# A graph layer with a gated update: the source product made in the first part and loaded as two parts, edges ranked in two streams, gamma and beta in PSUM

## Chip, cores and metric

One core of one Trainium2 chip. The metric is the device time of one execution in microseconds; the figure quoted is the median of three runs.

## The reference

There are 50,000 nodes with 256 features and 75,000 edges (25,000 random ones and one loop per node). The outer step adds the layer's output to x and normalises each row.

```
h    = concat(x[src], x[dst])                 # 75,000 x 512
msg  = silu(h @ W1.T + b1) @ W2.T + b2
agg  = segment_sum(msg, src) / (count + 1e-8)
gi   = agg @ w_ih.T + b_ih ;  gh = x @ w_hh.T + b_hh
r, z = sigmoid(gi_rz + gh_rz)
n    = tanh(gi_n + r * gh_n)
new  = (1 - z) * n + z * x
y    = gamma * (new - mean) / sqrt(var + 1e-5) + beta
out  = layernorm(x + y)
```

## The kernel before

Nodes are taken in 391 tiles of 128 rows. W1 is cut into a half for the source (w1a) and one for the destination (w1b), so an edge's argument is a[src] + b[dst], with a = x @ w1a and b = x @ w1b + b1. Each fp32 product is made of three products of fp32r parts (high by high, high by low, low by high), 6 matmuls for 256 output columns: a helper writes the high part with ScalarE and the low part (value less high part) with VectorE.

**First part** (blocks of MT = 4 tiles, up to MP = 3 pairs of edge columns in each; `macro_steps` unrolls them). For each tile TensorE transposes x (L381), ScalarE writes `xt_high` (L457), VectorE `xt_low` (L524), TensorE makes b in a bank that ScalarE filled with b1 (L391, L466), and ScalarE copies it out to `rows` (L473), which SP stores to `xb_rows` in DRAM (L354). Beside it the edges are sorted into a table by their source's tile. The edges lie in 586 columns of 128. For each column VectorE makes a one-hot matrix of the tiles (L509); TensorE adds up counts in two banks with the matrices `tri`, `rest` and `ones16` (L397, six matmuls for a pair of columns); VectorE reads each edge's rank out of the bank (L517); for a block it makes indices `rank << 9 | tile` (L539); and GpSimd copies them (L581) and scatters the column's edges into the table by indirect DMA, one for each column (L583). At the end TensorE multiplies W2 by w_ih (L446), and the number of rounds is worked out: each round of the table holds 128 edges of each tile, and a branch with two rounds is taken where no tile has more than 256.

**Second part** (one loop, each engine with its own list of stages for different tiles). For each tile c TensorE does, in this order:

```
run(pe, ((0, spread_sources), (-1, transpose_mean), (0, hidden_gates), (-1, input_gates), (1, source_product), (0, sum_messages),
         (2, transposes), (0, hidden_candidate)), -2, NT + 1)
```

The first number is the tile's distance from c. `source_product` makes a of tile c + 1 (L872 with `sb_w1a`), ScalarE and VectorE cut it into `ah` and `al` (L1008, L1083), and `spread_sources` (L906, L907) multiplies these by a selection matrix so that each edge has its source's a. VectorE adds the gathered b rows (`got`, fetched by GpSimd, L1220) to give `pre` (L1055), ScalarE applies silu twice (L974, L977), GpSimd takes the low part of the messages (`message_low`, L1233), and `sum_messages` (L917, L918) adds them up by source. ScalarE scales the sum, TensorE transposes it (L926), ScalarE and VectorE cut it (`mh` L961, `ml` L1041), and `input_gates` (L932, L934, L872 with `sb_wc`) finishes the gates. After it come `trz` (L984), `reset_gate` (L1071), `candidate_input` (L1078), `candidate` (L1002), on GpSimd `differ` (L1227), then `gated_difference` (L1088), `new_state` (L1094), the norms, `centred_gamma` (L1129), `add_beta` (L1136) and `residual` (L1144). `hidden_candidate` (L896, L872) writes half of the bank `b_n` and waits until `candidate_input` of the tile before has read it:

```
pe.wait_ge(S["cand_in_done"], XS * u + c)
```

All L872 matmuls come from one helper, `split_product`.

Of the kernel before, what the change touches and what calls it, by code (L numbers as in the profile page):

```python
# [25 lines left out]
F32 = mybir.dt.float32  # L26
# [15 lines left out]
TW = 1 << ES  # L42
ROUND = P * TW
# [15 lines left out]
GROUP = 3  # L59
LO = 8  # L60
# [5 lines left out]
def build(nc, x, src, dst, W1, b1, W2, b2, w_ih, w_hh, b_ih, b_hh, gamma, beta, out):  # L66
    ctx = ExitStack()
    with ctx:
# [31 lines left out]
        rounds_i = sb("rounds_i", [P, 1], I32)  # L100

# [51 lines left out]
        with ExitStack() as tmp:  # L153
# [19 lines left out]
            with nc.Block() as block:  # L173
# [81 lines left out]
                def _(dve):  # L255
# [17 lines left out]
                    nc.vector.tensor_copy(tile_f[:, :], tile_i[:, :])  # L273
                    dve.wait_ge(prep, 2)
# [11 lines left out]
        high2_done = sem("high2_done")  # L286
        low2_done = sem("low2_done")
# [17 lines left out]
        with ExitStack() as tmp:  # L305
# [9 lines left out]
            rounds_f = tb("rounds_f", [P, 1], F32)  # L315
            rounds_t = tb("rounds_t", [P, 1], I32)
            xt_high = tb("xt_high", [P, 2, KC, P], F32R)
            xt_low = tb("xt_low", [P, 2, KC, P], F32R)
            rows = tb("rows", [P, 2, MT, D], F32)

            rank_bank = banks[0:2]
            xt_bank = banks[2:4]
            row_bank = banks[4:6]
            wc_bank = (banks[6], banks[7], banks[2])
# [22 lines left out]
            with nc.Block() as block:  # L347
                @block.sync
                def _(sp):
                    def store(u, c):  # L350
                        rows_out, np_, nq = node_rows(xb_rows, u, c)

                        sp.wait_ge(row_evac, 2 * MT * u + (MT * c + tiles_of(c)))
                        sp.dma_start(rows_out, rows[0:np_, c % 2, 0:nq, :]).then_inc(row_stored[c % 2], 16)  # L354

# [12 lines left out]
                    sp.wait_ge(row_stored[1], 16 * (MACROS // 2))  # L368

# [3 lines left out]
                def _(pe):  # L373
# [10 lines left out]
                    def product(u, c, q):  # L384
# [9 lines left out]
                        last.then_inc(rowmm_done, 1)  # L394

# [927 lines left out]
```

## Time and profile before

| what | value |
|---|---|
| median of three runs | 3592.36 us (3591.85 to 3597.19) |
| profiled execution, time | 3598.29 us |
| profiled execution, span of its instructions | 3596.6 us |
| TensorE busy | 3464.2 us (96%) |
| VectorE busy | 3199.6 us (89%) |
| GpSimd busy | 2647.2 us (74%) |
| ScalarE busy | 2216.7 us (62%) |
| moved by DMA | 312.60 MB, mean 87 GB/s |

The span runs from the first instruction to the last. "Busy" is the time in which an engine had an instruction of its own in work; waits aren't in it. The first part ends at about 812 us, so shares of the whole span mix two stages with different limits, and each has to be read by itself. In the rows below PE is TensorE, PEld its weight loads, DVE VectorE, ACT ScalarE, POOL GpSimd and SPq the queue on SyncE.

### The profile page before, as it was taken

The page shows a single profiled execution, that of the slowest core. Times are in us where ns is not written, and L with a number is a line of the kernel's source. Part 1 is how long each engine was busy: PE and PEld are TensorE (multiplying, and loading weights), DVE is VectorE, ACT ScalarE, POOL GpSimd, SP SyncE. Part 2 cuts the span into 40 slices and gives each one's busy share as a digit, 9 for nine tenths or more (in the row PEclk, how much of TensorE's full clock was granted, in tenths as well). Part 3 has the DMA queues.
Part 4 walks back from the last instruction along what each step waited for, and adds up shares of the span by engine and source line. Part 5 has one row for each costly group of instructions (what it writes and reads, how often), then busy time and mean ns, then how long its engine had stood idle before and what let it go on. Part 6 is the DMA issues. An engine that isn't in the chain of part 4 may idle for free.

```text
span 3596.6 us, 90585 instructions
## 1 busy us (share of the span) xinstructions
PE 3464.2 (96%) x23720; PEld 3071.5 (85%) x23721; DVE 3199.6 (89%) x10586; ACT 2216.7 (62%) x5589; POOL 2647.2 (74%) x3189
## 2 busy tenths in 40 slices
PE   6999999988999999999999999999999999999998
PEld 5777777767999999999999999999999999999997
DVE  6888888776999999999999999999999999999998
ACT  3555555545666666666666666666666666666665
POOL 4777777775777777777777777777777777777775
PEclk9999999998999999999999999999999999999999
DMA  4333333332222222222222222222222222222221
GB/s 130 136 135 135 135 135 135 134 112 70 76 76 73 73 76 76 74 75 73 76 76 74 72 76 76 74 73 74 76 75 74 73 75 76 74 74 73 76 76 55
DMA packets 200734, 312.60 MB, mean 87 GB/s; under 512 B 47542, under 2 KB 149718, under 8 KB 200696
## 3 DMA queue, kind: packets, MB, share of 16 engines
q1 hardware_dynamic: 144408, 209.29, 17.3%
q0 software_dynamic: 56288, 102.89, 10.2%
q8 instruction: 14, 0.23, 0.0%
q14 instruction: 24, 0.20, 0.0%
HBM read 208.78 MB, written 103.22 MB: 87 GB/s over the span
## 4 chain that ended last, share of the span: by engine, by line
PE 76%; DVE 1%; issue 0%; POOL 0%; ACT 0%; DMA 0%; SPq 0%; DVEq 0%; POOLq 0%; ACTq 0%
PE bank L872 53%; PE bank L926 4%; PE bank L918 3%; PE bank L917 3%; PE bank L906 3%; PE bank L932 2%; PE bank L907 2%; PE bank L861 2%; PE bank L896 2%; PE bank L934 1%; PE bank L863 1%; DVE sb_pre L1055 0%; DVE sb_xn L1094 0%; DVE sb_stats L1099 0%; DVE sb_cand_in L1078 0%
## 5 line engine op out<-in xcount | busy, mean ns | idle before, releaser
L1220 POOL DMA_INDIRECT sb_got<-xb_rows,sb_slot x782 | 777.3, 994 | 196.2 <-issue 193.1
L1233 POOL TENSOR_TENSOR sb_msg_l<-sb_msg,sb_msg_h 128x512 fp32r<-128x512 f32 x391 | 572.5, 1464 | 217.5 <-ACT sb_msg L977 209.4
L872 PE MATMUL bank<-sb_whh,sb_xh 128*128 128x512 f32 (+1 forms) x3128 | 706.2, 348 | 0.0
L583 POOL DMA_INDIRECT edge_table<-sb_pay,sb_index x586 | 577.2, 985 | 165.3 <-issue 116.9
L872 PE MATMUL bank<-sb_wc,sb_mh 128*128 128x512 f32 (+1 forms) x3128 | 679.4, 340 | 0.0
L872 PEld LDWEIGHTS bank<-sb_wc,sb_mh 128*128 128x128 f32 x3128 | 509.2, 189 | 72.7
L872 PEld LDWEIGHTS bank<-sb_whh,sb_xh 128*128 128x128 f32 x3128 | 477.6, 190 | 35.4
L872 PE MATMUL bank<-sb_wc,sb_ml 128*128 128x512 f32 (+1 forms) x1564 | 399.6, 336 | 0.0
L961 ACT ACTIVATE sb_mh<-bank 128x384 fp32r<-128x384 f32 x391 | 192.4, 492 | 334.9 <-PE bank L926 334.9
L872 PE MATMUL bank<-sb_whh,sb_xl 128*128 128x512 f32 (+1 forms) x1564 | 396.7, 335 | 0.0
L1008 ACT ACTIVATE sb_ah<-bank 128x256 fp32r<-128x256 f32 x391 | 150.2, 384 | 366.8 <-PE bank L872 366.8
L391 PE MATMUL bank<-sb_w1b,sb_xt_high 128*128 128x256 f32 x1564 | 298.4, 312 | 57.0 <-DVE sb_xt_low L524 56.9
L1227 POOL TENSOR_TENSOR sb_diff<-sb_xs,sb_cand 128x256 f32<-128x256 f32 x391 | 290.0, 742 | 70.8 <-ACT sb_cand L1002 70.2
L391 PEld LDWEIGHTS bank<-sb_w1b,sb_xt_high 128*128 128x128 f32 x1564 | 225.8, 189 | 98.8 <-DVE sb_xt_low L524 78.9
L1253 POOL TENSOR_TENSOR sb_rstd<-sb_arg,sb_columns 128x2 f32<-128x2 f32 (+1 forms) x393 | 284.6, 724 | 30.7
L473 ACT ACTIVATE sb_rows<-bank 128x256 f32<-128x256 f32 x391 | 149.2, 382 | 255.8 <-PE bank L391 254.6
L517 DVE CUSTOM_DVE_ANT_0 sb_scratch<-bank,sb_onehot 128x392 f16<-128x392 f32 x586 | 305.0, 557 | 0.3 <-PE bank L397 0.3
L1136 DVE TENSOR_TENSOR sb_xbeta<-sb_xs,sb_beta_b 128x256 f32<-128x256 f32 x391 | 304.1, 778 | 0.1
L872 PEld LDWEIGHTS bank<-sb_wc,sb_ml 128*128 128x128 f32 x1564 | 266.7, 188 | 33.9
L872 PEld LDWEIGHTS bank<-sb_whh,sb_xl 128*128 128x128 f32 x1564 | 265.3, 188 | 35.2
L1013 ACT ACTIVATE sb_mean<-bank,sb_inv 128x256 f32<-128x256 f32 x391 | 186.1, 476 | 173.4 <-DVE sb_inv L1118 172.9
L1055 DVE TENSOR_TENSOR sb_pre<-bank,sb_got 128x512 f32<-128x512 f32 x391 | 270.5, 692 | 19.2 <-PE bank L907 3.0
(145 smaller groups left out, 9817.8 us busy)
## 6 DMA issues: line engine op xcount, KB each, us to landing
sb_xs<-in_x_dram SPq DMA_DIRECT2D x390, 128.0 KB, 2.0
out_dram<-sb_out_sb SPq DMA_DIRECT2D x390, 128.0 KB, 1.7
sb_x<-in_x_dram SPq DMA_DIRECT2D x97, 512.0 KB
xb_rows<-sb_rows SPq DMA_DIRECT2D x97, 512.0 KB
sb_got<-xb_rows,sb_slot POOLq DMA_INDIRECT x782, 2.9
edge_table<-sb_pay,sb_index POOLq DMA_INDIRECT x586
sb_whh_raw<-in_L_gnn_w_hh_dram SPq DMA_DIRECT2D x1, 768.0 KB, 12.5
sb_wih_raw<-in_L_gnn_w_ih_dram SPq DMA_DIRECT2D x1, 768.0 KB, 14.1
```

The costliest lines, as they stand in the source:

```text
L391: last = nc.tensor.matmul(row_bank[q % 2][:, 0:D], xt[:, q % 2, d, :], w[:, d, :], start=False, stop=(n == 5), skip_group_check=True)
L517: nc.vector.tensor_tensor_reduce(out=scratch[:, half, :], in0=rank_bank[half][:, 0:NW], in1=onehot[:, q, half, :], scale=1.0, scalar=0.0, ...
L583: pool.indirect_dma_start(table, bass.IndirectOffsetOnAxis(ap=index[:, c % 2, n:n + 1], axis=0), pay[:, c % 2, n:n + 1], None, bounds_chec ...
L872: mm = nc.tensor.matmul(bank, left(k), right[:, k, a:z], start=first and n == 0, stop=last and n == 5)
L961: nc.scalar.activation(mh[:, c % 2, :], b_mean[:, 0:3 * P], ACT.Copy).then_inc(S["mh_done"], 1)
L1013: nc.scalar.activation(mean[:, c % 2, 0:D], b_sum[:, 0:D], ACT.Copy, scale=inv[:, 1, c % 2:c % 2 + 1]).then_inc(S["mean_ready"], 1)
L1055: nc.vector.tensor_tensor(pre[:, c % 2, :], b_pre[:, :], got[:, c % 3, :], ALU.add).then_inc(S["pre_ready"], 1)
L1136: nc.vector.tensor_tensor(xbeta[:, c % 3, :], xs[:, c % XS, :], beta_b[:, :], ALU.add).then_inc(S["xbeta_done"], 1)
L1220: pool.indirect_dma_start(got[:, c % 3, r * D:(r + 1) * D], None, xb_rows, bass.IndirectOffsetOnAxis(ap=slot[:, (c // GROUP) % 2, r, c % G ...
L1227: nc.gpsimd.tensor_tensor(diff[:, c % 2, :], xs[:, c % XS, :], cand[:, c % 2, :], ALU.subtract).then_inc(S["diff_done"], 1)
L1233: nc.gpsimd.tensor_tensor(msg_l[:, c % 2, :, :], msg[:, :, :], msg_h[:, c % 2, :, 0:D].bitcast(F32), ALU.subtract).then_inc(S["msg_l_done" ...
L1253: nc.gpsimd.tensor_tensor(rstd[:, c % 3, k], arg[:, c % 3, k], columns[:, 0:2][:, k], ALU.pow).then_inc(S["rstd_done"], 1)
```

## The change

The product with w1a moves from the second part to the first. There TensorE makes it for each tile right behind the product with w1b, into a bank of its own (`a_bank`); ScalarE writes its high part and VectorE its low part into `parts`, and SP stores both to a new DRAM tensor `xa_rows` (2 KB for each node). In the second part `source_product`, `source_high` and `source_low` are gone, and SP loads the two parts of a tile (`load_parts`, two tiles ahead, three buffers).

The ranks are kept in two streams: even edge columns are counted in bank 0, odd ones in bank 1, each by itself, with four matmuls for a pair of columns in place of six. An odd column's edges get the bit 512 in the tile's number, and the index is `rank << 10 | tile`, so the streams take turns in the table's rows. The number of rounds follows from twice the larger of the two counts.

ScalarE copies gamma and beta to the PSUM bank that has become free, and `centred_gamma` and `add_beta` read them there.

```diff
+        xa_rows = nc.dram_tensor("xa_rows", [N, 2, D], F32, kind="Internal").ap()
...
+                        parts_out, np_, nq = node_rows(xa_rows.rearrange("n h d -> n (h d)"), u, c)
+                        sp.wait_ge(al2_done, 2 * MT * u + (MT * c + tiles_of(c)))
+                        sp.dma_start(parts_out, parts[0:np_, c % 2, 0:nq, :, :].rearrange("p q h d -> p q (h d)").bitcast(F32)).then_inc(a_stored[c % 2], 16)
...
                         last.then_inc(rowmm_done, 1)
+                        if k >= 2:
+                            pe.wait_ge(al2_done, 2 * MT * u + (k - 1))
+                        n = 0
+                        for xt, w in ((xt_high, w1a[0]), (xt_high, w1a[1]), (xt_low, w1a[0])):
+                            for d in range(KC):
+                                last = nc.tensor.matmul(a_bank[q % 2][:, 0:D], xt[:, q % 2, d, :], w[:, d, :], start=(n == 0), stop=(n == 5))
+                                n += 1
+                        last.then_inc(amm_done, 1)
...
-                        if not first:
-                            pe.wait_ge(rank_read[0], 2 * MP * u + g)
-                            count(0, rest, q - 1, 0)
-                            count(0, ones16, q - 1, 1)
-                        pe.wait_ge(onehot_ready, 2 * MP * u + (g + 1))
-                        count(0, tri, q, 0, first, True).then_inc(rank_mm[0], 1)
-                        if not first:
-                            pe.wait_ge(rank_read[1], 2 * MP * u + g)
-                            count(1, rest, q - 1, 1)
-                        count(1, ones16, q, 0, first)
-                        count(1, tri, q, 1, False, True).then_inc(rank_mm[1], 1)
+                        for half in range(2):
+                            if first:
+                                pe.wait_ge(onehot_ready, 1)
+                            else:
+                                pe.wait_ge(rank_read[half], 2 * MP * u + g)
+                                count(half, rest, q - 1, half)
+                                pe.wait_ge(onehot_ready, 2 * MP * u + (g + 1))
+                            count(half, tri, q, half, first, True).then_inc(rank_mm[half], 1)
...
+                    def source_high(u, c, q):
+                        k = MT * c + q
+                        act.wait_ge(amm_done, 2 * MT * u + (k + 1))
+                        if q == 0 and c >= 2:
+                            act.wait_ge(a_stored[c % 2], 16 * u + 16 * (c // 2))
+                        nc.scalar.activation(parts[:, c % 2, q, 0, :], a_bank[q % 2][:, 0:D], ACT.Copy).then_inc(ah2_done, 1)
...
+                    def source_low(u, c, q):
+                        k = MT * c + q
+                        dve.wait_ge(ah2_done, 2 * MT * u + (k + 1))
+                        nc.vector.tensor_tensor(parts[:, c % 2, q, 1, :], a_bank[q % 2][:, 0:D], parts[:, c % 2, q, 0, :].bitcast(F32),
+                                                ALU.subtract).then_inc(al2_done, 1)
...
                                 read_ranks(u, c, q)
+                            if q >= 1:
+                                source_low(u, c, q - 1)
+                            elif c >= 1:
+                                source_low(u, c - 1, MT - 1)
...
+                    nc.scalar.activation(gamma_p, gamma_b[:, :], ACT.Copy)
+                    nc.scalar.activation(beta_p, beta_b[:, :], ACT.Copy)
...
+                    def load_parts(u, c):
+                        if c >= AS:
+                            sp.wait_ge(S["pre_done"], XS * u + (c - AS + 1))
+                        sp.dma_start(part[0:rows_of(c), c % AS, :, :].rearrange("p h d -> p (h d)").bitcast(F32),
+                                     tile_rows(xa_rows.rearrange("n h d -> n (h d)"), u, c)).then_inc(a_loaded[c % AS], 16)
...
-                        run(sp, ((LOAD, load), (STORE, store)), -LOAD, NT - STORE)
+                        run(sp, ((LOAD, load), (LOAD_PARTS, load_parts), (STORE, store)), -LOAD, NT - STORE)
...
-                        pe.wait_ge(S["a_ready"], XS * u + (c + 1))
+                        pe.wait_ge(a_loaded[c % AS], 16 * (XS // AS) * u + 16 * (c // AS + 1))
...
-                        run(pe, ((0, spread_sources), (-1, transpose_mean), (0, hidden_gates), (-1, input_gates), (1, source_product), (0, sum_messages),
+                        run(pe, ((0, spread_sources), (-1, transpose_mean), (0, hidden_gates), (-1, input_gates), (0, sum_messages),
                                  (2, transposes), (0, hidden_candidate)), -2, NT + 1)
...
-                        nc.vector.tensor_tensor(xbeta[:, c % 3, :], xs[:, c % XS, :], beta_b[:, :], ALU.add).then_inc(S["xbeta_done"], 1)
+                        nc.vector.tensor_tensor(xbeta[:, c % 3, :], xs[:, c % XS, :], beta_p, ALU.add).then_inc(S["xbeta_done"], 1)
```

## Rows read from the trace of the kernel before

**Rows 1.** By stretch: us; busy PE, PEld, DVE, ACT, POOL; clock, DMA share, GB/s.

```profile
100.00:790.00 690.00, 626.74 (x4422) 489.60 (x4420) 555.19 (x2121) 349.80 (x1152) 540.70 (x621) 1.00 0.39 134
1000.00:3500.00 2500.00, 2499.08 (x17065) 2286.30 (x17064) 2333.10 (x7465) 1652.52 (x3910) 1859.43 (x2251) 1.00 0.25 75
```

**Rows 2.** Timeline of GpSimd, first part: start, duration, instruction, [idle before <- releaser].

```profile
403.95 0.22 POOL L581 COPY sb_index_all<-sb_index 128x6 int32 x1
...
411.76 0.20 POOL L581 COPY sb_index_all<-sb_index 128x6 int32 x1
```

**Rows 3.** Timeline of TensorE, start and middle of the first part.

```profile
38.03 0.38 PE L381 MATMUL bank<-sb_ident,sb_x 128*128 128x128 f32 x2
...
43.52 0.38 PE L381 MATMUL bank<-sb_ident,sb_x 128*128 128x128 f32 x2
...
44.45 0.38 PE L381 MATMUL bank<-sb_ident,sb_x 128*128 128x128 f32 x2
...
403.16 0.38 PE L381 MATMUL bank<-sb_ident,sb_x 128*128 128x128 f32 x2
...
405.08 0.38 PE L381 MATMUL bank<-sb_ident,sb_x 128*128 128x128 f32 x2
```

**Rows 4.** Timeline of the end of the first part.

```profile
797.69 5.34 PE L446 MATMUL bank<-sb_wih_t,sb_w_raw 128*128 128x256 f32 x24
...
806.26 0.97 POOL L583 DMA_INDIRECT edge_table<-sb_pay,sb_index  x1 [0.30 <-issue]
812.71 0.82 SPq L676 DMA_DIRECT2D sb_raw<-edge_table  x2
```

**Rows 5.** Timeline of TensorE in the second part.

```profile
2007.57 0.40 PE L872 MATMUL bank<-sb_wc,sb_ml 128*128 128x256 f32 x2
2007.69 0.54 PEld L872 LDWEIGHTS bank<-sb_w1a,sb_xh 128*128 128x128 f32 x4
...
2008.40 0.19 PEld L917 LDWEIGHTS bank<-sb_msg_h,sb_sel 128*128 128x128 f32 x1
...
2009.30 0.36 PE L896 MATMUL bank<-sb_hn_bias,sb_ones 128*128 128x256 f32 x1
...
2014.60 0.40 PE L872 MATMUL bank<-sb_wc,sb_ml 128*128 128x256 f32 x2
```

**Rows 6.** Timeline of VectorE and GpSimd in the second part.

```profile
2009.34 0.41 DVE L1083 TENSOR_TENSOR sb_al<-bank,sb_ah 128x256 fp32r<-128x256 f32 x1
...
2009.48 0.74 POOL L1227 TENSOR_TENSOR sb_diff<-sb_xs,sb_cand 128x256 f32<-128x256 f32 x1 [0.17 <-ACT sb_cand L1002]
...
2009.74 0.75 DVE L1136 TENSOR_TENSOR sb_xbeta<-sb_xs,sb_beta_b 128x256 f32<-128x256 f32 x1
...
2013.34 1.49 POOL L1233 TENSOR_TENSOR sb_msg_l<-sb_msg,sb_msg_h 128x512 fp32r<-128x512 f32 x1 [0.29 <-ACT sb_msg L977]
2013.36 0.42 DVE L1094 SCALAR_TENSOR_TENSOR sb_xn<-sb_zd,sb_cand 128x256 f32<-128x256 f32 x1
```

**Rows 7.** Timeline of the last tiles.

```profile
3574.33 1.19 POOL L1233 TENSOR_TENSOR sb_msg_l<-sb_msg,sb_msg_h 128x512 fp32r<-128x512 f32 x1 [2.55 <-ACT sb_msg L977]
3574.43 1.37 DVE L1094 SCALAR_TENSOR_TENSOR sb_xn<-sb_zd,sb_cand 128x256 f32<-128x256 f32 x1
...
3577.22 0.42 DVE L1078 SCALAR_TENSOR_TENSOR sb_cand_in<-sb_u_sb,bank 128x256 f32<-128x256 f32 x1
...
3577.69 0.39 PE L896 MATMUL bank<-sb_hn_bias,sb_ones 128*128 128x256 f32 x1 [0.84 <-DVE sb_cand_in L1078]
...
3582.47 0.40 PE L872 MATMUL bank<-sb_wc,sb_ml 128*128 128x256 f32 x2
...
3582.98 0.42 DVE L1071 SCALAR_TENSOR_TENSOR sb_u_sb<-sb_trz,bank 128x256 f32<-128x256 f32 x1 [0.44 <-PE bank L872]
3583.43 0.42 DVE L1078 SCALAR_TENSOR_TENSOR sb_cand_in<-sb_u_sb,bank 128x256 f32<-128x256 f32 x1
3583.77 0.42 DVE L1136 TENSOR_TENSOR sb_xbeta<-sb_xs,sb_beta_b 128x256 f32<-128x256 f32 x1
```

More of the change, by code:

```diff
@@ L42 @@
 TW = 1 << ES
+RS = ES + 1
 ROUND = P * TW
@@ L59 @@
 GROUP = 3
+AS = 3
 LO = 8
@@ L286, in build @@
         high2_done = sem("high2_done")
+        amm_done = sem("amm_done")
+        ah2_done = sem("ah2_done")
+        al2_done = sem("al2_done")
+        a_stored = [sem(f"a_stored{n}") for n in range(2)]
         low2_done = sem("low2_done")
@@ L319, in build @@
             rows = tb("rows", [P, 2, MT, D], F32)
+            parts = tb("parts", [P, 2, MT, 2, D], F32R)
             rank_bank = banks[0:2]
@@ L433, in _ @@
                     product(0, MACROS - 1, LAST_MT - 1)
-                    pe.wait_ge(rank_read[0], PAIRS)
-                    count(0, rest, LAST_MP - 1, 0)
-                    count(0, ones16, LAST_MP - 1, 1, False, True).then_inc(counts_done, 1)
+                    for half in range(2):
+                        pe.wait_ge(rank_read[half], PAIRS)
+                        last = count(half, rest, LAST_MP - 1, half, False, True)
+                    last.then_inc(counts_done, 1)
                     pe.wait_ge(late_loaded, 64)
+                    pe.wait_ge(al2_done, NT)
                     for n, bank in enumerate(wc_bank):
-                        if n == 2:
-                            pe.wait_ge(low2_done, NT)
                         for half in range(2):
@@ L617, in build @@
             xl = tb("xl", [P, 2, KC, P], F32R)
-            ah = tb("ah", [P, 2, D], F32R)
-            al = tb("al", [P, 2, D], F32R)
+            part = tb("part", [P, AS, 2, D], F32R)
             pre = tb("pre", [P, 2, FAST * D], F32)
@@ L765, in build @@
             x_loaded = [sem(f"x_loaded{n}") for n in range(XS)]
+            a_loaded = [sem(f"a_loaded{n}") for n in range(AS)]
             gathered = [sem(f"gathered{n}") for n in range(3)]
@@ L844, in _ @@
                     with sp.If(rounds["SP"] <= FAST):
-                        run(sp, ((LOAD, load), (STORE, store)), -LOAD, NT - STORE)
+                        run(sp, ((LOAD, load), (LOAD_PARTS, load_parts), (STORE, store)), -LOAD, NT - STORE)
                     with sp.Else():
-                        in_turn(sp, (load, further, store), further)
+                        in_turn(sp, (load, load_parts, further, store), further)
                     for n in range(3):
@@ L905, in spread_sources @@
                         for r in range(FAST):
-                            nc.tensor.matmul(b_pre[:, r * D:(r + 1) * D], sel_t[:, c % 3, r * P:(r + 1) * P], ah[:, c % 2, :], start=True, stop=False)
-                            last = nc.tensor.matmul(b_pre[:, r * D:(r + 1) * D], sel_t[:, c % 3, r * P:(r + 1) * P], al[:, c % 2, :], start=False, stop=True)
+                            nc.tensor.matmul(b_pre[:, r * D:(r + 1) * D], sel_t[:, c % 3, r * P:(r + 1) * P], part[:, c % AS, 0, :], start=True, stop=False)
+                            last = nc.tensor.matmul(b_pre[:, r * D:(r + 1) * D], sel_t[:, c % 3, r * P:(r + 1) * P], part[:, c % AS, 1, :], start=False, stop=True)
                         last.then_inc(S["pre_done"], 1)
@@ L940, in further @@
                         pe.wait_ge(S["m_selt_copied"], q + 1)
-                        nc.tensor.matmul(b_pre[:, 0:D], m_sel_t[:, :], ah[:, c % 2, :], start=True, stop=False)
-                        nc.tensor.matmul(b_pre[:, 0:D], m_sel_t[:, :], al[:, c % 2, :], start=False, stop=True).then_inc(S["m_spread"], 1)
+                        nc.tensor.matmul(b_pre[:, 0:D], m_sel_t[:, :], part[:, c % AS, 0, :], start=True, stop=False)
+                        nc.tensor.matmul(b_pre[:, 0:D], m_sel_t[:, :], part[:, c % AS, 1, :], start=False, stop=True).then_inc(S["m_spread"], 1)
                         pe.wait_ge(S["m_low_done"], q + 1)
```

77 lines of the change are left out of this document (40 added, 37 removed).

## The prediction

> **What bounds the kernel now.** I read the busy shares first, then the timeline of each part, then its ends. The reader is to see that the two parts have different bounds [rows 1]: in the second part TensorE is busy for 2499 of 2500 us, in the first for 627 of 690 (0.91), both at full granted clock (1.00, the 2.4 GHz level).
>
> First part: the bound is GpSimd's queue. A block of four tiles takes 411.76 - 403.95 = 7.81 us from one copy of the indices to the next [rows 2], and six scatters of 0.97 us with an issue gap of 0.30 [rows 4] fill it. TensorE needs less. A tile with counts takes 405.08 - 403.16 = 1.92 us, one without 44.45 - 43.52 = 0.93 us [rows 3], so three of the first and one of the second make 6.69 us, and 1.1 us of each block is slack.
>
> Second part: one tile every 7.03 us, from the end of the input gates at 2007.57 + 0.40 = 2007.97 to 2014.60 + 0.40 = 2015.00 [rows 5]. Call that end T. TensorE has no gap there, so every column taken away counts until something else is late.
>
> **First part, step by step.** The source product adds six matmuls of 256 columns to each tile. In the second part the same six take 2008.40 - 2007.69 = 0.71 us [rows 5]. A pair of edge columns needs four counting matmuls in place of six: one is (1.92 - 0.93) / 6 = 0.165 us, so a pair saves 0.33 us and keeps 0.66. A tile without counts becomes 0.93 + 0.71 = 1.64 us, and 391 tiles and 293 pairs make 391 x 1.64 + 293 x 0.66 = 835 us from the first tile at 38 us: TensorE would end at 873. A block is 3 x 2.30 + 1.64 = 8.54 us, more than GpSimd's 7.81, so the bound moves from GpSimd to TensorE and the 1.1 us of slack pay for only a part of the product.
>
> After that comes GpSimd's rest. The last block (three tiles, two pairs: 3 x 1.64 + 2 x 0.66 = 6.2 us) starts at 866.4; the scatters of the block before it run 7.8 us from there, then a copy and four scatters, 5.3 us: 879.5. TensorE's product of the weights (5.34 us) and its evacuation end by then too. Now the last scatter ends at 807.2 and the next block of code starts at 812.71, 5.5 us later [rows 4]; so it would start at 885.0, that is **+72 us**.
>
> Beside it on VectorE: 555 us of 690 is 6.3 us per block [rows 1]; four subtractions at 0.41 us [rows 6] make 8.0 of 8.54. That is nearly full and has a chain: evacuation on ScalarE after the product, subtraction, then the next one-hots and counts read. Walking one tile, the second half of the counts is read about 0.15 us before TensorE asks for it. I add **5 us** for slips and keep 0 to 55 as bounds (nothing, or a block at 9.1 us). ScalarE is busy 0.51 of the time and gets 4 x 0.38 us: hidden by its idle time. The DMA engines are at 0.39 with 134 GB/s [rows 1]. The parts add 1 MB to the 1 MB of a block, so 2.1 MB in 8.54 us is 245 GB/s, a share of 0.7 at the same cost per byte; SP waits for the last subtraction before it issues the store, and behind it stands the next load of x, which is needed a whole block later. Hidden. Three small operations on VectorE at the end lie under the weights' product.
>
> The two streams leave the table as full as before: the largest tile has 219 edges now, and in the inputs the largest stream of a tile has 118, so twice that is 236, under 256. The kernel stays in its two-round branch.
>
> **Second part, step by step.** TensorE loses 0.71 us per tile: the floor is 6.32. The removed product stood between T and two things that need a while after T, and served as their cover.
>
> The first is the hidden candidate's product. It writes the bank that VectorE reads for the candidate's input, so it waits for that. Now it starts at 2009.30, T + 1.33 [rows 5]; without the product TensorE is there at T + 0.62. The shortest chain from T stands at the end of the trace, where VectorE was waiting: the gate's operation starts 3582.98 - (3582.47 + 0.40) = 0.11 us after T, and the candidate's input 3583.43 - 3582.98 = 0.45 after that; from its start at 3577.22 to the matmul at 3577.69 it is 0.47 [rows 7]. The sum is 0.11 + 0.45 + 0.47 = 1.03; with the spacing of 0.42 to 0.45 that these two operations show I take 1.01. So of 0.71 us a gap of about 0.39 opens, and 1.33 - 1.01 = **0.32 us per tile** is left. The bounds are 0.2 (another wait behind it, see below) and 0.54 (only the second chain counts).
>
> The second is the sum of messages. The low part of the messages ends at 2013.34 + 1.49 = 2014.83 [rows 6], and TensorE would come for it where the source product's weights load now, 2007.69 + 7.03 = 2014.72. With a semaphore that is a wait of 0.17 us, but it lies ahead of the wait of the candidate's product and inside it: a message that ends up to T + 0.04 costs nothing more.
>
> GpSimd is busy for 1859 of 2500 us, 5.23 us per tile [rows 1], of a period of 6.71; with its issue gaps it is 6.0. Every third tile it also copies slots, 0.4 us. It fits, with little left in that tile.
>
> Gamma and beta. Adding beta takes 0.75 us at 2009.74, while GpSimd's difference runs from 2009.48 to 2010.22 [rows 6]; with GpSimd idle the same instruction takes 0.42 us [rows 7]. So 0.33 us of it are a wait for GpSimd. Gamma's multiplication likewise ends late. An operation with one operand in PSUM and one in SBUF takes 0.41 beside GpSimd [rows 6], and I take that. VectorE gains 0.33 + 0.2 us, and 0.34 for the subtraction that is gone, about 0.9 us of a 7.03 us tile. None of it is on the path: VectorE would be free for the gate's operation at T - 0.07 and waits until T + 0.11. The residual, still SBUF with SBUF, will meet the difference in beta's place and wait until it ends, about T + 2.25; the sum that follows is due at T + 2.5. I cost this edit at nothing; with the source product kept it would be nothing as well, since TensorE has no gap now.
>
> The Trainium skill, page "SBUF — State Buffer", section "SBUF: two separate sides", says that VectorE and GpSimd share a pair of ports under an exclusive lock: a VectorE operation with two SBUF inputs and a GpSimd operation block each other, and whichever starts first keeps the pair to its end. By it the two edits are worth what the rows give, and nothing in time while the path is elsewhere; but where GpSimd came first at the new state the kernel would be at 3842, the third rival below. The rows of beta agree with it.
>
> The new load (256 KB per tile, on SP's queue between the load of x and the store) is issued two tiles ahead; the 13 us of these hide it, and 0.25 of the DMA engines' time is taken now [rows 1]. The first spreading of sources waits for a load and not for a product and two evacuations: **-3 us**, once.
>
> **Sum.** 3598.3 (the profiled execution) + 72 + 5 - 391 x 0.32 (125) - 3 = 3547. The median of the runs shown is 5.9 us below the profiled execution: **3541 us**.
>
> **Rivals.**
> 1. First part slower than its TensorE work. For it: VectorE at 8.0 of 8.54 and the short chain. Against it: all waits have their cause a tile earlier. At 9.1 us per block 55 us more: 3596. Chance 0.14.
> 2. The second part is held by the messages alone (6.49 per tile). For it: the 0.11 from T is read off few tiles. 391 x 0.54 = 211 in place of 125: 3455. Chance 0.07.
> 3. The order between GpSimd and VectorE flips at the new state. For it: the messages' subtraction starts at 2013.34 and the new state at 2013.36, and VectorE wins (0.42; GpSimd takes 1.49) [rows 6]; at the end, with GpSimd 0.10 ahead, it is the other way round: 1.37 against 1.19 [rows 7]. Then VectorE is 0.95 late, the gate's operation comes at T + 0.88 in place of T + 0.11, and each tile takes 0.77 more: 391 x 0.77 = 301, 3842, slower than before. It decides from 0.06 us or so, and cancels the gain where some 67 tiles flip. Against it: both operations hang on the same evacuation of the mean, and their distance shouldn't change. Chance 0.10.
> 4. GpSimd's slot tile or another wait takes 0.1 to 0.2 of the 0.32: 3580 to 3619. Chance 0.08.
> 5. The added product is hidden in the first part as before: 3541 - 77 = 3464. The count of TensorE's work speaks against it (8.54 against 7.81). Chance 0.03.
>
> **Numbers.** The forecast itself has 0.58, with a range of its own of 3505 to 3575. The range of 3475 to 3605 takes in the first and most of the fourth rival, and leaves out the second, third and fifth, 0.2 together. About 0.2% (7 us) is what a measurement can tell from no change. Faster: 0.58 + 0.07 + 0.03 and half of the first and the fourth, less a little, 0.77; same 0.07; slower, the third and the tails of the first and fourth, 0.16.
>
> **What would show it.** In the first part, blocks at 8.5 us and a full TensorE, with GpSimd idle; the next block of code at about 885 to 890 us. In the second, tiles at 6.7 us, with TensorE idle some 0.4 us ahead of the candidate's product, released by the candidate's input; beta at 0.42, the residual longer than now; the new state still at 0.42. I am wrong if the new state takes 1.37, if a block takes over 9 us, or if no gap opens at the candidate's product.

## The result and the profile after

The changed kernel takes **3639.49 us** (median of three runs, 3638.42 to 3639.78) beside 3592.36: ratio 1.0126, 95% interval 1.0103 to 1.0149, so it is slower by 1.3%. I had forecast 3541 us and faster. Its profiled execution took 3639.49 us with a span of 3637.8, 41.2 us more than the span before. In this profile the execution is no longer than the median; before it was 5.9 us longer, and I had carried that over. The three runs before are 3591.85, 3592.36 and 3597.19 us, and the medians of the same kernel beside the experiments are 3592.05 to 3598.04, so two kernels of different experiments can't be told apart below some 6 us; the ratios, each to the kernel before beside it, can be set side by side.

The view by stretch, with the same columns as [rows 1]:

```profile
100.00:790.00 690.00, 683.75 (x5306) 609.99 (x5305) 591.26 (x2184) 422.45 (x1326) 473.27 (x546) 1.00 0.66 237
1000.00:3500.00 2500.00, 2439.85 (x15265) 2127.13 (x15264) 2299.85 (x7272) 1557.61 (x3637) 1892.71 (x2301) 1.00 0.37 115
```

The bound of the first part has moved from GpSimd (540.70 us before) to TensorE, which is now busy for 684 of 690 us. In the second part TensorE now has idle time, 60 of 2500 us. The granted clock is 1.00 in both stretches, and the DMA share is 0.66 with 237 GB/s, near the 0.7 and 245 GB/s of the prediction.

The timeline at the boundary, which answers to [rows 4], and the first spreading of sources:

```profile
914.90 0.37 SPq L724 DMA_DIRECT2D sb_raw<-edge_table  x1
...
929.40 0.58 PE L957 MATMUL bank<-sb_part,sb_sel_t 128*128 128x256 f32 x1 [0.94 <-DMA sb_part<-xa_rows]
```

This splits the result. The second block of code starts at 914.90 in place of 812.71: **+102.2 us** where I had +77. What follows takes 3637.8 - 914.9 = 2722.9 us in place of 3596.6 - 812.7 = 2783.9: **-61 us** where I had -128. So 25 us were missed in the first part and 67 in the second, and both have to be found. With the 5.9 us from above they are the 98 us between 3541 and 3639.

**First part.** The timeline of TensorE and VectorE over one block, TensorE's transposes (L399) beside those of [rows 3]:

```profile
399.34 0.38 PE L399 MATMUL bank<-sb_ident,sb_x 128*128 128x128 f32 x2
...
399.95 0.42 DVE L562 TENSOR_TENSOR sb_parts<-bank,sb_parts 128x256 fp32r<-128x256 f32 x1 [0.82 <-ACT sb_parts L502]
...
400.30 0.17 DVE L577 SCALAR_TENSOR_TENSOR sb_index<-sb_rank_i,sb_tile_i 128x6 int32<-128x6 int32 x1
...
400.92 0.55 DVE L541 TENSOR_SCALAR sb_onehot<-sb_tiles,sb_tile_f 128x392 f16<-128x392 f16 x2 [0.46 <-issue]
...
401.64 0.38 PE L399 MATMUL bank<-sb_ident,sb_x 128*128 128x128 f32 x2
...
402.34 0.34 PE L423 MATMUL bank<-sb_onehot,sb_rest 128*128 128x392 f16 x1 [0.32 <-DVE sb_rank L549]
...
404.59 0.38 PE L399 MATMUL bank<-sb_ident,sb_x 128*128 128x128 f32 x2
...
406.89 0.39 PE L399 MATMUL bank<-sb_ident,sb_x 128*128 128x128 f32 x2
...
408.53 0.38 PE L399 MATMUL bank<-sb_ident,sb_x 128*128 128x128 f32 x2
```

From one transpose to the next it is 2.30, 2.95, 2.30 and 1.64 us. Three of the four are the forecast's, to the hundredth. The tile that follows the block's turn is too long: 2.95 here, then 2.57, 2.51 and 2.42 in the next three blocks, where the loop's code has no branch back. The rows say why: VectorE stands for 0.82 us waiting for ScalarE's high part before `source_low` (L562), and behind it in its list are the index, the next one-hots and the reading of the counts, for which TensorE then waits (402.34). Four blocks take 35.4 us, 8.85 each, in place of 8.54.

**Second part.** TensorE and VectorE around the hand-over, beside [rows 5 to 7]:

```profile
2006.93 0.40 PE L927 MATMUL bank<-sb_wc,sb_ml 128*128 128x256 f32 x2
...
2007.43 0.42 DVE L1115 SCALAR_TENSOR_TENSOR sb_u_sb<-sb_trz,bank 128x256 f32<-128x256 f32 x1
...
2007.89 0.42 DVE L1122 SCALAR_TENSOR_TENSOR sb_cand_in<-sb_u_sb,bank 128x256 f32<-128x256 f32 x1
...
2008.46 0.36 PE L947 MATMUL bank<-sb_hn_bias,sb_ones 128*128 128x256 f32 x1 [0.16 <-DVE sb_cand_in L1122]
2008.56 0.42 DVE L1176 TENSOR_TENSOR sb_xbeta<-sb_xs,bank 128x256 f32<-128x256 f32 x1
2008.84 0.74 POOL L1267 TENSOR_TENSOR sb_diff<-sb_xs,sb_cand 128x256 f32<-128x256 f32 x1 [0.34 <-ACT sb_cand L1053]
2008.90 0.96 DVE L1184 SCALAR_TENSOR_TENSOR sb_o_sb<-sb_g_sb,sb_rstd,sb_xbeta 128x256 f32<-128x256 f32 x1
...
2012.53 1.48 POOL L1273 TENSOR_TENSOR sb_msg_l<-sb_msg,sb_msg_h 128x512 fp32r<-128x512 f32 x1 [0.52 <-ACT sb_msg L1028]
2012.54 0.42 DVE L1134 SCALAR_TENSOR_TENSOR sb_xn<-sb_zd,sb_cand 128x256 f32<-128x256 f32 x1
...
2013.79 0.40 PE L927 MATMUL bank<-sb_wc,sb_ml 128*128 128x256 f32 x2
```

T, the end of the input gates' products, is 2007.33; the gate's operation starts at T + 0.10 and the candidate's input 0.46 later, as forecast. But the candidate's product starts at 2008.46, T + 1.13 and not T + 1.01: it is 0.15 us behind the end of the candidate's input (2008.31), where it was 0.05 at the end of the trace before. Its own list from there to the last product of the gates is longer too: 5.344 us as a mean over 18 tiles, against 5.300. Then 0.40 + 1.13 + 5.344 = 6.87 us, which is the time from one tile to the next (mean of 13 or 14 tiles at four places, 6.871 to 6.873; before 7.025 to 7.028). The row puts TensorE's idle time ahead of the product at 0.16 us, where I had forecast some 0.4. Forecast: 0.40 + 1.01 + 5.30 = 6.71. The step to explain is 0.12 for the hand-over and 0.044 for the list, 391 x 0.164 = 64 of the 67 us.

Beta takes 0.42, as forecast. The residual is held in its place (0.96) and ends at T + 2.53, where I had 2.25; it is off the path all the same. The new state takes 0.42 beside a GpSimd whose recorded start is 0.01 us *ahead* of it, and in the whole trace it takes over 0.8 us in 2 of 391 tiles (before in 1): rival 3 didn't come.

### The profile page after: what moved, and what is told of

Read it like the earlier page. It is cut to its first block, busy times and chain, and to the rows that moved or that the text cites. A ratio compares the mean times of both kernels' runs of the same rounds, so it can differ in the third digit from the quotient of the medians.

```text
span 3637.8 us, 90994 instructions
## 1 busy us (share of the span) xinstructions
PE 3500.2 (96%) x23135; PEld 3064.6 (84%) x23136; DVE 3233.5 (89%) x10590; ACT 2216.4 (61%) x5591; POOL 2632.1 (72%) x3189
## 4 chain that ended last, share of the span: by engine, by line
DVE 32%; PE 29%; issue 10%; ACT 3%; DVEq 1%; DMA 0%; POOL 0%; SPq 0%; POOLq 0%
PE bank L927 15%; DVE sb_g_sb L1169 4%; DVE sb_u_sb L1115 4%; DVE sb_cand_in L1122 4%; PE bank L947 4%; DVE sb_stats L1139 4%; DVE sb_stats L1189 3%; DVE sb_xn L1134 3%; ACT sb_mh L1012 3%; PE bank L958 3%; PE bank L957 3%; PE bank L977 2%; DVE sb_pre L1099 2%; DVE sb_sel L1107 2%; DVE sb_shift L1208 2%
## 5 line engine op out<-in xcount | busy, mean ns | idle before, releaser
L1053 ACT ACTIVATE sb_cand<-sb_cand_in 128x256 f32<-128x256 f32 x391 | 163.2, 417 | 477.5 <-DVE sb_cand_in L1122 477.5
L1184 DVE SCALAR_TENSOR_TENSOR sb_o_sb<-sb_g_sb,sb_rstd,sb_xbeta 128x256 f32<-128x256 f32 x391 | 364.6, 932 | 0.1
L1035 ACT ACTIVATE sb_trz<-bank 128x512 f32<-128x512 f32 x391 | 234.2, 599 | 62.2 <-PE bank L927 55.1
L562 DVE TENSOR_TENSOR sb_parts<-bank,sb_parts 128x256 fp32r<-128x256 f32 x391 | 165.9, 424 | 113.7 <-ACT sb_parts L502 105.0
```

What stands on the lines that cost most here:

```text
L1035: nc.scalar.activation(trz[:, c % 2, :], b_rz[c % 2][:, :], ACT.Tanh, scale=0.5).then_inc(S["trz_done"], 1)
L1184: nc.vector.scalar_tensor_tensor(out=o_sb[:, c % 3, :], in0=g_sb[:, c % 2, :], scalar=rstd[:, c % 3, 0:1], in1=xbeta[:, c % 3, :], op0=ALU ...
```

## The experiments

Each was run in three rounds beside the kernel before. The edits are to the changed kernel, where nothing else is said.

**e1: the second wait.** The change gave `hidden_candidate` a wait of its own for `xl_done`, which `source_product` had held. `hidden_gates` of the same tile stands earlier in TensorE's list and has waited for it already.

```diff
                     def hidden_candidate(u, c):
-                        pe.wait_ge(S["xl_done"], XS * u + (c + 1))
                         if c >= 1:
                             pe.wait_ge(S["cand_in_done"], XS * u + c)
```

> The changed kernel, but the hidden candidate's product waits for the candidate's input alone; the wait for the low part of x, which the hidden gates' product has already made in the same step, is left out. Theory A (the second wait instruction costs the 0.10 us by which TensorE starts later than in the last tiles of the kernel before, 0.15 against 0.05 after the candidate's input): the candidate's product starts T + 1.03, a tile takes 6.77 us, the kernel 3600 us. Theory B (0.15 is what this hand-over costs in a running pipeline, whatever waits stand there): 6.87 us per tile and 3639 us.

Measured: 3616.93 us (3615.85 to 3617.28), ratio to before 1.0051 (1.0034 to 1.0068), 22.6 us less than the change. Its timeline at the hand-over:

```profile
2000.59 0.42 DVE L1121 SCALAR_TENSOR_TENSOR sb_cand_in<-sb_u_sb,bank 128x256 f32<-128x256 f32 x1
...
2001.07 0.38 PE L946 MATMUL bank<-sb_hn_bias,sb_ones 128*128 128x256 f32 x1
```

The product starts 0.06 us behind the end of its input in place of 0.15. The trace of the change shows what stood between. The line of the second wait has an instruction of its own in every tile (390 times 51 ns):

```profile
L946 PEldq EVENT_SEMAPHORE  x390: 51/51/51, 941.6 to 3618.7; - x195
```

It carries the wait for the candidate's input, which comes last, and the weight load behind it carries the wait for `xl_done`, satisfied long before. In e1 the load itself waits for the candidate's input, as in the kernel before. Whether the two waits in the other order would cost anything wasn't tried.

The tile takes 6.81 us, 0.06 less and not 0.09, as TensorE's list from there on became 0.03 us longer (5.37); why is open. Theory A had 6.77 us a tile and 3600 us: the mechanism is shown, its price was put too high. It was not the whole of the second part.

**e2: the low part one tile later.** In the first part `source_low` of a tile moves one tile back in VectorE's list, to a point where ScalarE has long finished.

```diff
-                            if q >= 1:
-                                source_low(u, c, q - 1)
+                            if q >= 2:
+                                source_low(u, c, q - 2)
                             elif c >= 1:
-                                source_low(u, c - 1, MT - 1)
+                                source_low(u, c - 1, MT - 2 + q)
```

> The changed kernel, but in the first part VectorE writes the low part of the source product one tile later, so that it doesn't stand and wait for ScalarE ahead of the next one-hots. Theory A (the 0.31 us per block over 8.54 is VectorE's chain behind that wait: every block's first tile takes 2.42 to 2.95 us in place of 2.30): most of it goes, blocks at 8.54 to 8.65, the kernel 10 to 30 us shorter, 3610 to 3630. Theory B (the excess comes from the branch back of the loop and address registers on VectorE's queue, or from the new stores): blocks stay at 8.8 us and the kernel at 3639.

Measured: 3611.31 us (3608.07 to 3612.6), ratio 1.0034 (1.0021 to 1.0046), 28 us less than the change. TensorE's transposes now:

```profile
402.43 0.38 PE L399 MATMUL bank<-sb_ident,sb_x 128*128 128x128 f32 x2
...
404.73 0.38 PE L399 MATMUL bank<-sb_ident,sb_x 128*128 128x128 f32 x2
...
406.38 0.38 PE L399 MATMUL bank<-sb_ident,sb_x 128*128 128x128 f32 x2
...
408.67 0.38 PE L399 MATMUL bank<-sb_ident,sb_x 128*128 128x128 f32 x2
...
410.97 0.38 PE L399 MATMUL bank<-sb_ident,sb_x 128*128 128x128 f32 x2
```

2.30, 1.65, 2.29, 2.30: the long tile is gone from every block (8.545 us), and 0.31 x 98 = 30 us was the price of the order in VectorE's list. The second block of code starts at 886.9, 28.0 us earlier and within the 885 to 890 of the forecast: this is the first part's miss, whole.

**e3: gamma and beta back in SBUF.** The two copies by ScalarE are dropped, and `centred_gamma` and `add_beta` read `gamma_b` and `beta_b`.

> The changed kernel with gamma and beta read from SBUF as before; all else stays. Theory A (VectorE's time there is covered): beta is back at 0.75, gamma at 0.64, the residual at 0.47, and the kernel stays at 3639 within 0.3%. Theory B (VectorE is now so near to the path that gamma's 0.2 us delay the gate's operation): up to 0.2 us per tile, 3639 to 3717.

Measured: 3647.12 us (3645.1 to 3652.29), ratio 1.0139 (1.0123 to 1.0156): 7.6 us more than the change.

```profile
2004.39 0.43 DVE L1174 TENSOR_TENSOR sb_xbeta<-sb_xs,sb_beta_b 128x256 f32<-128x256 f32 x1
2004.67 0.75 POOL L1265 TENSOR_TENSOR sb_diff<-sb_xs,sb_cand 128x256 f32<-128x256 f32 x1 [0.21 <-ACT sb_cand L1051]
2004.74 0.96 DVE L1182 SCALAR_TENSOR_TENSOR sb_o_sb<-sb_g_sb,sb_rstd,sb_xbeta 128x256 f32<-128x256 f32 x1
```

Without the subtraction `al` ahead of it, beta starts early enough to be clear of GpSimd's difference from SBUF too (0.43 in place of 0.75). The collision is in the residual (0.96) in either version, so Theory A's 0.75 for beta and 0.47 for the residual are wrong; its time, within 0.3%, holds. Only gamma changes, 0.62 against 0.48. The intervals of e3 and of the change overlap, so the 7.6 us (0.2%) aren't clear of noise: no price of the PSUM edit is shown, as the forecast had it.

**e4: a second bank for the candidate's product.** With gamma and beta in SBUF their bank is free. `b_n` becomes two banks that take turns, so that `hidden_candidate` waits for the candidate's input of two tiles before; the second wait is gone as in e1.

```diff
-                        if c >= 1:
-                            pe.wait_ge(S["cand_in_done"], XS * u + c)
-                        nc.tensor.matmul(b_n[:, D:2 * D], ones2[:, :], hn_bias[:, :], start=True, stop=False)
+                        if c >= 2:
+                            pe.wait_ge(S["cand_in_done"], XS * u + (c - 1))
+                        nc.tensor.matmul(b_n[c % 2][:, D:2 * D], ones2[:, :], hn_bias[:, :], start=True, stop=False)
```

> The changed kernel with gamma and beta in SBUF and the bank that this frees used as a second bank for the candidate, so that the hidden candidate's product waits for the candidate's input of two tiles before, not one. Theory A (that wait holds the second part): the gap ahead of the candidate's product goes; the next bound is the message chain at 6.5 to 6.6 us per tile, the kernel at 3495 to 3535 us, faster than both. Theory B (VectorE or GpSimd is the bound behind it, with gamma and beta waiting for GpSimd again): 6.75 to 6.87 us, 3590 to 3639.

Measured: 3551.29 us (3549.25 to 3552.59), ratio 0.9868 (0.9851 to 0.9884): faster than both kernels, and above Theory A's 3495 to 3535. The median tile takes 6.54 us, as that theory has it, but the mean is 6.65, because every tenth one is 0.9 us longer or more. Such a tile in the timeline:

```profile
2110.13 1.76 DVE L1104 TENSOR_SCALAR sb_sel<-sb_lane,sb_slot 128x128 f16<-128x128 f16 x2
2110.43 1.70 DVE L1131 SCALAR_TENSOR_TENSOR sb_xn<-sb_zd,sb_cand 128x256 f32<-128x256 f32 x1
2110.63 1.21 POOL L1270 TENSOR_TENSOR sb_msg_l<-sb_msg,sb_msg_h 128x512 fp32r<-128x512 f32 x1
...
2111.93 0.42 ACT L1038 ACTIVATE sb_sel<-sb_sel 128x256 fp32r<-128x256 f16 x1 [1.16 <-DVE sb_sel L1104]
```

Both of VectorE's entries (0.39 and 0.42 us in the tile before) are held until GpSimd's operation ends at 2111.84: the selects end 0.05 us behind it, the new state 0.29. GpSimd takes 1.21 us here, and 1.41 in the tile before, in which VectorE isn't held. This is the mechanism of rival 3. The new state takes over 0.8 us in 34 of 391 tiles of this kernel and in 2 of the change. The recorded starts don't tell who gets its way: here VectorE's are 0.50 and 0.20 us *ahead* of GpSimd's, and VectorE is held; in the change GpSimd's is 0.01 us ahead, and VectorE isn't.

**e5: e4 and e2 together.**

> The kernel with two banks for the candidate's product (e4), and with source_low one tile later in the first part (e2). Theory (the two losses are apart: one in VectorE's chain at a block's first tile in the first part, one in the hand-over from cand_in to TensorE in the second): both gains add up, 3551 less 28 is about 3523 us (3515 to 3530), tile pitches of the first part 2.30, 2.30, 1.65, 2.30 and of the second as in e4. Rival (the 28 us of e2 came from the state in which the first part leaves the second, not from the blocks): 3545 to 3555 us.

Measured: 3518.49 us (3507.55 to 3525.12), ratio 0.9801 (0.9785 to 0.9818). It is within the 3515 to 3530 expected: 33 us less than e4, where 28 were. The four runs spread over 18 us and the two kernels ran beside different runs of the kernel before (the ratios differ by 0.0067, 24 us), so that the gains add up is shown to some 10 us.

**e6: e5 with VectorE's list in another order.**

```diff
-(-1, mean_low), (-5, shift_row), (-4, residual_stats), (-4, residual_stats_there), (-2, gated_difference),
-(-4, residual_moments), (2, select), (-2, new_state), (1, x_low),
+(-1, mean_low), (-2, gated_difference), (2, select), (-2, new_state), (-5, shift_row), (-4, residual_stats),
+(-4, residual_stats_there), (1, x_low), (-4, residual_moments),
```

> As e5, with VectorE's list in another order in the second part: gated_difference, select and new_state directly behind mean_low, before shift_row and the residual's statistics; x_low behind them. Theory (in e4 every tenth tile lost 0.87 us because GpSimd's message_low started just ahead of VectorE's select or new_state, which then waited until it ended): with these two some 0.5 us ahead of message_low no tile loses it, 39 x 0.87 = 34 us come back, and the time is 3523 less 34, about 3489 us, less still (3445 to 3475) if the earlier select also takes the message chain forward. Rival (the collisions only move to the operation of VectorE that now stands where select stood, or the later x_low delays the transposed parts): 3515 us or more, with as many long tiles as e4.

Measured: 3493.96 us (3492.94 to 3495.87), ratio 0.9728 (0.9712 to 0.9744).

```profile
2007.27 0.41 DVE L1105 TENSOR_SCALAR sb_sel<-sb_lane,sb_slot 128x128 f16<-128x128 f16 x2
2007.59 0.42 DVE L1132 SCALAR_TENSOR_TENSOR sb_xn<-sb_zd,sb_cand 128x256 f32<-128x256 f32 x1
2008.86 1.21 POOL L1271 TENSOR_TENSOR sb_msg_l<-sb_msg,sb_msg_h 128x512 fp32r<-128x512 f32 x1
```

VectorE is through 0.85 us before GpSimd starts. Of 92 tiles at three places one is over 0.4 us too long, against 11 of 92 in e4. The median tile is still 6.55, so the earlier select didn't take the message chain forward. The theory's first figure (3489) holds within 5 us, its second doesn't; against e5 the gain is 24.5 us where 34 was expected.

**e7: the kernel before with the two rank streams alone.** Asked whether they do anything by themselves.

> The kernel before with nothing but the two rank streams. Theory (the first part of the kernel before went at GpSimd's pace of 7.81 us a block, and TensorE had time to spare): no change, within 0.2% of before (3592 to 3602 us beside before in the same job), though TensorE's busy time falls by some 97 us. Rival (the ranks' chain, two banks read one after the other, was part of the pace): 10 to 30 us faster, as the second bank's count no longer waits for the first column's one-hot and rank.

Measured: 3614.04 us (3613.48 to 3614.49), ratio **1.0061** (1.0044 to 1.0077). Neither theory. The first part is as the first of them says: blocks of 7.8 us, TensorE at 577 of 690 us in place of 627, the second block of code at 814.36 (before 812.71). The gain in TensorE's time buys nothing, as GpSimd is the bound there. The loss is in the second part, whose code the edit doesn't touch: 7.066 to 7.070 us a tile in place of 7.025 to 7.028.

**e8: the change with the one rank stream of before.**

> The changed kernel with the one rank stream of before (six counting matmuls for a pair of columns in place of four); all else as in the change. Theory (TensorE is the bound of the changed first part): each block is longer by its six added matmuls, 3 pairs x 2 x 0.165 = 0.99 us, over 98 blocks 97 us: about 3736 us (3715 to 3745). Rival (VectorE's chain at the block's first tile is the bound in every block and hides part of it): 3670 to 3710 us.

Measured: 3707.95 us (3707.67 to 3708.9), ratio 1.0322 (1.0305 to 1.034), 68 us more than the change. TensorE's transposes:

```profile
402.48 0.38 PE L395 MATMUL bank<-sb_ident,sb_x 128*128 128x128 f32 x2
...
405.13 0.38 PE L395 MATMUL bank<-sb_ident,sb_x 128*128 128x128 f32 x2
```

A tile with counts takes 2.65 us, 0.35 more, and VectorE's chain is hidden again but for one tile in four blocks (2.79 us): a block is 9.6 us. Against 8.85 that is some 0.75 x 98 = 73 us; the start of the second part moved by 990.1 - 914.9 = 75.2. The time lies in the rival's range (3670 to 3710) and below the theory's. So the streams are worth 68 to 75 us here, and e2's slip is the part of their gain that VectorE's list took back.

**e9, e10, e11: why the same code ran slower.** e7 reserves room for `tile_rows_i`, 392 integers (1568 bytes, 24.5 x 64), ahead of most of the second part's buffers. e9 is the kernel before with an unused buffer of that size there; e10 the kernel before with six small matmuls ahead of the first loop, so that TensorE's code lies further on; e11 is e9 with 400 integers (1600 bytes, 25 x 64).

```diff
         rounds_i = sb("rounds_i", [P, 1], I32)
+        spare_rows = sb("spare_rows", [1, NW], I32)
```

> The kernel before with one unused row of 392 integers reserved in SBUF where the change puts tile_rows_i, so that later buffers lie 1568 bytes further on; no instruction changes. Asked: why the second part, whose code is the same, took 7.07 us a tile instead of 7.03 with only the rank streams changed. Theory (the place of the buffers in SBUF sets it): 7.05 to 7.08 us a tile, 0.3 to 0.5% slower than before. Rival (it doesn't): 7.03 us a tile and the time within 0.1% of before.

> The kernel before with six more small matmuls for TensorE ahead of the first part's loop (three on each of two banks, the same values that are written there already), so that all its later code lies further on; about 1 us of work once. Theory (the place of TensorE's code sets the 0.04 us a tile): the tile's pitch in the second part moves by 0.02 us or more in either direction, so the time by over 8 us. Rival (it doesn't): 7.03 us a tile, the time within 0.1% of before.

> The kernel before with an unused row of 400 integers (1600 bytes, 25 x 64) reserved where e9 reserved 392 (1568 bytes, 24.5 x 64). Theory (what costs 0.04 us a tile in e9 is that later buffers lie half of 64 bytes off from where they lay before): 7.03 us a tile and the time within 0.1% of before. Rival (any move of the buffers costs it): 7.05 to 7.08 us a tile, 0.3 to 0.5% slower, as e9.

Measured: e9 1.0041 (1.0027 to 1.0055), 7.061 to 7.068 us a tile; e10 1.0000 (0.9991 to 1.0010), 7.026 to 7.027; e11 0.9993 (0.9983 to 1.0003), 7.008 to 7.017. The same two matmuls of TensorE's list in e9 and then in e11:

```profile
2007.78 0.36 PE L897 MATMUL bank<-sb_hn_bias,sb_ones 128*128 128x256 f32 x1
...
2013.11 0.40 PE L873 MATMUL bank<-sb_wc,sb_ml 128*128 128x256 f32 x2
```

```profile
2008.24 0.36 PE L897 MATMUL bank<-sb_hn_bias,sb_ones 128*128 128x256 f32 x1
...
2013.52 0.39 PE L873 MATMUL bank<-sb_wc,sb_ml 128*128 128x256 f32 x2
```

5.33 and 5.28 us here, 5.346 and 5.296 as means of 18 tiles: 1568 bytes that nobody uses cost it, 1600 bytes don't. Nothing waits between these two; some thirty matmuls share the 0.05 us. The place of TensorE's code, e10's question, has no such effect.

**e12: e6 with the room reserved so that later buffers keep their place within 64 bytes** (`tile_rows_i` 400 integers for 392, `more_i` 784 for 392).

> e6 with tile_rows_i reserved as 400 integers and more_i as 784, so that the buffers of the second part lie at the same place within 64 bytes as in the kernel before. Theory (place within 64 bytes matters to TensorE's list, which goes without a break in e6 for most tiles): 0.03 to 0.05 us a tile less than e6, 12 to 20 us, about 3478 us against e6's 3494. Rival (no such effect, or e6 is bound by another engine): within 0.1% of 3494 us.

Measured: 3468.42 us (3467.91 to 3469.73), ratio 0.9639 (0.9623 to 0.9655), 25.5 us less than e6 and the best of all. It gains in both parts: a block takes 8.38 us in place of 8.545 (tiles of 2.26 and 1.60 for 2.30 and 1.65), 16 us, and the second part is 11 us shorter. I had expected 12 to 20 us, from the second part alone.

**e13: the same room in the changed kernel, nothing else; e14: e1, e2 and e13 together.**

> The changed kernel with nothing changed but the room reserved for tile_rows_i (400 integers for 392) and more_i (784 for 392), so that later buffers lie at the same place within 64 bytes as in the kernel before. Theory (part of what the forecast missed is the place of the buffers, which the change moves by half of 64 bytes): 0.04 us a tile less in the second part, 15 us, and up to 0.17 us a block, 16 us, in the first: 3608 to 3625 us beside 3639. Rival (after's lists have idle time that swallows it): 3635 to 3642 us.

> The changed kernel with the three causes found taken away together: one wait in hidden_candidate (e1), source_low one tile later (e2), and the buffers at their place within 64 bytes. Theory (the three are apart, and they are what lay between forecast and result): 3639 less 22.6, 28 and 15 to 34: 3552 to 3574 us, faster than before by 0.6 to 1.2%, block 8.38 us, tile 6.76 us. Rival (they overlap, or another wait takes their place): 3580 to 3600 us, no faster than before by more than 0.2%.

Measured: e13 3613.05 us (3612.81 to 3614.18), ratio 1.0045 (1.0029 to 1.0062), 26 us less than the change: its tile takes 6.80 to 6.82 us, as TensorE's list is down to 5.28, and its first part ends 6.8 us earlier (908.15). e14 3553.24 us (3550.79 to 3555.17), ratio **0.9876** (0.9859 to 0.9892): 1.2% faster than before. The hand-over in e14:

```profile
2024.10 0.39 PE L928 MATMUL bank<-sb_wc,sb_ml 128*128 128x256 f32 x2
2025.05 0.42 DVE L1122 SCALAR_TENSOR_TENSOR sb_cand_in<-sb_u_sb,bank 128x256 f32<-128x256 f32 x1
...
2025.53 0.39 PE L947 MATMUL bank<-sb_hn_bias,sb_ones 128*128 128x256 f32 x1
...
2030.84 0.39 PE L928 MATMUL bank<-sb_wc,sb_ml 128*128 128x256 f32 x2
```

T + 1.04, then 5.31 us: a tile of 6.75 where I had forecast 6.71. Its first part ends at 875.08 (forecast 890), its block is 8.41 us. With the three causes away the kernel comes within 12 us of the forecast. That closeness is partly luck: the first part is 15 us shorter than forecast, as rounding the sizes speeds up its blocks, and the second is over 20 us longer. The three add up: 0.0075, 0.0092 and 0.0081 of the ratio each by itself, 0.0250 together.

## Why the prediction was wrong

**The bound of the first part moves from GpSimd to TensorE (+72 us): right.** The tile with counts takes 2.30 us, the one without 1.64, and GpSimd is down to 473 of 690 us. e8 and e2 confirm the pricing from both sides.

**The term for slips (+5 us, bounds 0 to 55): mis-sized.** It was 30 us of blocks. The prediction walked an ordinary tile of VectorE's list and found 0.15 us to spare. It didn't walk the tile at the block's turn, where the index, and in every fourth block the branch back (the gap of 0.46 us), come on top behind the wait for ScalarE. e2 shows the chain and gives all of it back.

**The gate's operation at T + 0.11 and the candidate's input 0.45 later: right.**

**The hand-over from the candidate's input to TensorE (0.47, "I take 1.01"): mis-sized by 0.12 us a tile, 47 us.** The row that I took it from was an instruction with one open wait. In the change the moved `xl_done` wait stands beside it. I counted the change's waits only for what they wait for, not for what it costs TensorE to take one more; e1 gives 0.09 of the 0.12 back at the hand-over. Another 0.02 is my own rounding: the rows add up to 1.03, and I took 1.01 for it.

**TensorE's own list unchanged (5.30 us from the candidate's product to T): wrong by 0.044 us a tile, 17 us.** No step of the prediction named it: 5.30 was carried over without a reason. e9 and e11 show that the place of the buffers moves this list by 0.05 us, and e13 gives 0.06 back in the change; by e12 and e13 it also costs TensorE's tiles of the first part.

**-3 us at the start: -1.5.** From the start of the second block of code to the first spreading it is 929.40 - 914.90 = 14.5 us, against 828.66 - 812.71 = 15.95 before:

```profile
828.66 0.58 PE L906 MATMUL bank<-sb_ah,sb_sel_t 128*128 128x256 f32 x1 [0.29 <-DVE sb_al L1083]
```

**The PSUM edit at nothing, the residual in beta's place, the streams' table still in two rounds, the DMA share: right**, the first by e3 to within 0.2%. None of them was part of the miss.

**The rivals.** Rival 1 (VectorE's chain in the first part) came at 0.31 of its 0.56 us a block, and rival 4 (another wait takes 0.1 to 0.2 of the 0.32) came with 0.16. I had them as alternatives with chances of 0.14 and 0.08; they came together, and the two of them, 25 us more than the slips I had allowed and 64 us, turned the sign of a gain of 51 us. Rival 3 stayed away; e4 shows that its mechanism is real. Its condition, "it decides from 0.06 us or so", is not borne out: it was read off recorded starts, and in e4 VectorE is held with its starts ahead of GpSimd's. What decides stays open. Of the mechanism the Trainium skill, page "SBUF — State Buffer", section "SBUF: two separate sides", says that a VectorE operation in a two-port mode or with two SBUF inputs and a GpSimd operation that reads SBUF exclude each other for the whole instruction; the trace of e4 agrees, with 1.76 us for the two selects (0.39 undisturbed) and 1.70 for the new state (0.42), both until GpSimd has ended.

**The sign.** A forecast of +77 and -128 is a small difference of two large terms. TensorE's list was the floor in the first part and the shortest chain from T in the second, so waits that were left out could only make either dearer, and I kept them as separate cases in place of adding them.

## What to carry to other kernels

When work moves to a stage that it will then bound, walk the *worst* iteration of every other engine's list there, the one with the branch back and the extra operations, and put operations that wait on another engine one iteration later in it. Where a removed instruction carried a wait, see which instruction inherits it: on the path even a wait that is long satisfied cost 0.09 us at the hand-over here and 0.06 us a tile. When a gain is a difference of two terms of opposite sign, add the small costs up as one case; and rerun an edit with its buffers' sizes rounded up before believing a difference of half a per cent.

## What the hardware showed that I had not expected

**The place of buffers in SBUF changes the speed of matmuls.** An unused row of 1568 bytes made the kernel before 0.41% slower (interval 0.27 to 0.55%), one of 1600 bytes did nothing; in the change and in e6 rounding the sizes gave 26 and 25.5 us, 0.7%. The tile with counts of the first part went from 2.30 to 2.26 us. The Trainium skill, page "SBUF — State Buffer", section "Specifications (TRN2)", gives lines of 16 bytes; 1568 is 98 of them, and by that alone nothing would change, so here the measurement decides. That it is the place within 64 bytes fits the four kernels, which were moved by 32 or 0 bytes of 64 alone; no other shift was tried, nor which buffer matters (weights, moving operand, or what ScalarE writes).

**A second wait on a TensorE instruction** put its start 0.15 us behind the last signal in place of 0.06: the wait that came last stood on an instruction of its own ahead of the weight load.

**VectorE's operations with one PSUM operand are no slower here than with both in SBUF:** beta takes 0.42 us from PSUM and 0.42 to 0.43 from SBUF, where GpSimd leaves it alone [rows 7]. Gamma takes 0.48 from PSUM, and 0.48 from SBUF in the last tiles of the kernel before, where GpSimd is idle; it is 0.62 to 0.64 in the tiles in which GpSimd's subtraction of the messages runs beside it.
